# A graph network kernel: row products over all 128 rows, and a shortened, reordered last step of each attention pass

**Profile.** The page is one execution under the profiler, slowest core; times in us unless marked ns, Lnnn a source line. Parts: engine busy times, 40 slices in busy tenths (PEclk is TensorE's granted clock), DMA queues, the critical chain, the costliest instruction groups (busy, mean ns, idle before and its releaser), DMA issues. The chain is left out here.

```text
span 6581.3 us, 173175 instructions
## 1 busy us (share of the span) xinstructions
PE 5717.0 (87%) x44274; PEld 3493.6 (53%) x44274; DVE 5192.9 (79%) x17757; ACT 1120.9 (17%) x4722; POOL 4548.9 (69%) x4915
## 2 busy tenths in 40 slices
PE   7997888888888888888888888888888888888887
PEld 5775555555555556555555555556555545555554
DVE  6557888888888887888888888887887878788877
ACT  3222111111111112111111111112111111111111
POOL 1223777777777775777777777775777777777775
PEclk9997888888888886888888888887888888888887
DMA  4553333333333333333333333333433333333333
GB/s 127 159 158 106 98 98 99 98 98 100 98 98 98 98 98 98 100 98 100 97 98 99 98 98 98 98 98 94 105 98 99 97 98 98 98 98 98 101 97 79
DMA packets 711040, 669.46 MB, mean 102 GB/s; under 512 B 395804, under 2 KB 532958, under 8 KB 710990
## 3 DMA queue, kind: packets, MB, share of 16 engines
q0 software_dynamic: 155168, 307.34, 19.0%
q1 hardware_dynamic: 526730, 308.56, 17.4%
q10 hardware_dynamic: 29092, 52.97, 2.6%
HBM read 646.47 MB, written 21.78 MB: 102 GB/s over the span
## 5 line engine op out<-in xcount | busy, mean ns | idle before, releaser
L1818 POOL DMA_INDIRECT Gall<-KV,sdn x4647 | 4412.3, 949 | 1446.1 <-issue 1372.0
L1115 PE MATMUL pG<-KVS,oh 128*128 128x512 f32 (+1 forms) x5226 | 2956.0, 721 | 25.6 <-DVE lm L835 6.4
L1115 PEld LDWEIGHTS pG<-KVS,oh 128*128 128x128 f32 x5226 | 1195.1, 240 | 1398.5 <-issue 1383.6
L1149 ACT ACTIVATE vals<-dd 128x16 f32<-128x16 f32 (+1 forms) x606 | 131.7, 217 | 3988.9 <-DVE dd L960 3940.6
L1103 PE MATMUL pY<-O,vals 128*66 128x42 f32 (+1 forms) x10576 | 755.6, 233 | 0.0
L882 DVE TENSOR_TENSOR kj<-Gall,pE 128x512 f32<-128x512 f32 x603 | 407.7, 676 | 402.4 <-DMA Gall<-KV,sdn 377.3
L1103 PEld LDWEIGHTS pY<-O,vals 128*66 128x66 f32 (+1 forms) x10576 | 683.2, 139 | 47.0 <-ACT vals L1157 35.2
L1088 PE MATMUL pY<-fw,Ob 128*42 128x6 bf16 (+1 forms) x4800 | 211.5, 166 | 457.7 <-DVE cr L933 456.8
L1036 PE MATMUL pE<-bd,ea 64*128 64x128 f32 x4848 | 472.5, 317 | 14.8 <-PEq L1400 13.4
L870 DVE SCALAR_TENSOR_TENSOR oh<-kb,prow,pM 128x512 f32<-128x512 int16 (+1 forms) x606 | 472.3, 779 | 15.4 <-DMA kb<-K 13.7
L896 DVE TENSOR_REDUCE al<-kj 128x16 f32<-128x512 f32 (+1 forms) x603 | 414.3, 687 | 20.8
(11 more groups left out here) (243 smaller groups left out, 6654.7 us busy)
## 6 DMA issues: line engine op xcount, KB each, us to landing
db<-D SPq DMA_DIRECT2D x606, 256.0 KB, 3.7
ea<-in_ea SPq DMA_DIRECT2D x606, 128.0 KB
Gall<-KV,sdn POOLq DMA_INDIRECT x4647
db<-D ACTq DMA_DIRECT2D x202, 256.0 KB, 3.6
qw<-QT SPq DMA_DIRECT2D x1818, 5.2 KB
dr<-in_dr SPq DMA_DIRECT2D x1212, 4.0 KB
ea<-in_ea SPq DMA_DIRECT2D x202, 64.0 KB, 3.5
sdn<-in_sdn SPq DMA_DIRECT2D x606, 12.0 KB
```

The lines of the kernel that those rows point to most:

```text
L1115: p = e.matmul(pG[:, 0:128 * m], oh[s.slot][:, n, :], KVS[:, 4 * q:4 * q + m, :].rearrange("p t c -> p (t c)"), start=k == 0 and n == 0, s ...
L1818: e.indirect_dma_start(G[u][:, j, :], None, kvtab, bass.IndirectOffsetOnAxis(ap=sdn[u][:, j:j + 1], axis=0)).then_inc(s_g[u], 16)
```

**Old kernel.**

- median of 3 runs: 6577.28 us
- the profiled execution: its own time, its span: 6583.01 us, 6581.3 us
- PE (TensorE matmul) busy: 5717.0 us (87%)
- DVE (VectorE) busy: 5192.9 us (79%)
- POOL (GpSimd) busy: 4548.9 us (69%), of it 4412.3 us in 4647 gathers
- POOL idle ahead of gathers: 1446.1 us, 1372.0 us of it "issue"
- ACT (ScalarE) busy: 1120.9 us (17%)
- mean granted TensorE clock: 0.854
- DMA: 669.46 MB, 102 GB/s

**Task.**

```python
h = relu(layernorm(x));  x = x + relu(segment_mean(relu([h[dst], ea16] @ W1 + b1)) + h @ Wres + bres)
h = relu(layernorm(x))
for l in range(3):                        # heads 2, 2, 1; 64 channels in all
    q, k, v = h @ Wq + bq, h @ Wk + bk, h @ Wv + bv
    e = ea32 @ We
    alpha = sum(q[dst] * (k[src] + e), -1) / sqrt(C)
    a = exp(alpha - segment_max(alpha, dst)[dst]);  a = a / (segment_sum(a, dst)[dst] + 1e-16)
    h = segment_sum(a * (v[src] + e), dst) + h @ Ws + bs      # prelu after l = 0 and 1
x = x + h
```

**Change tried.**

`hT` and `wn` get 128 partitions. Rows 65 to 127 of `wn` are zero by a memset on GpSimd, ahead of which the weight loads wait; rows 64 to 127 of `hT` are written by ScalarE from a column of the identity (one in row 64, zero below it). The products name `hT[:, ...]` and `wn[:, ...]`, so their text does not change, and they now take 128 rows. The last block of a pass holds 426 edges, so `tail` is 4 tiles: the drain gathers, adds, multiplies, reduces, weighs and sums 4 tiles of it in place of 8, and its row select falls away. The drain's order is new on VectorE and TensorE, and its four sums go to four PSUM banks in place of two.

```diff
-    hT = sb("hT", [65, NCOL])
+    hT = sb("hT", [128, NCOL])
-    wn = sb("wn", [65, 4, 256])
+    wn = sb("wn", [128, 4, 256])
+        self.tail = max(1, min(T, -(-(e - (self.blocks - 1) * BE) // 128)))
...
+        e.memset(wn[:, :, :], 0.0).then_inc(su_G, 1)           # pool_setup
+        e.wait_ge(su_G, pSG["wn0"])                            # sync_setup, ahead of the weight loads
-        e.wait_ge(su_G, pSG["ones"])
-        e.activation(hT[64:65, :], ones[64:65, 0:1].to_broadcast([1, NCOL]), ACT.Copy).then_inc(su_A, 1)
+        e.wait_ge(su_G, pSG["ident"])
+        e.activation(hT[64:128, :], ident[64:128, 64:65].to_broadcast([64, NCOL]), ACT.Copy).then_inc(su_A, 1)
...
-        nV = place(["sel0", "fhi1", "fm1", "flo1", "cr1", "d1_2", "d_2", "flag0", "vals2", "facc3", "acc3",
-                    "X1", "Mhi1", "Mm1", "Mlo1", "df1", "O0", "d1_1", "d_1", "kj0", "prod0", "alpha0", "vals1",
-                    "scan0", "facc2", "acc2", "fhi0", "fm0", "flo0", "cr0", "vj0",
-                    "X0", "Mhi0", "Mm0", "Mlo0", "df0", "d1_0", "d_0", "half0", "vals0",
-                    "facc1", "acc1", "facc0", "acc0"])
-        nP = place(["Fb1", "q0", "agg3", "Mn1", "Me1", "agg2", "aT0", "Fb0", "Mn0", "Me0", "agg1", "fac0", "agg0"])
+        TAIL = z.tail
+        HT = -(-TAIL // 4)
+        TT = 4 * HT
+        nV = place(["sel0", "kj0", "vj0", "flag0", "fhi1", "fm1", "flo1", "cr1", "prod0", "alpha0", "d1_2", "d_2",
+                    "X1", "Mhi1", "Mm1", "Mlo1", "df1", "scan0", "vals2", "O0", "cr0", "d1_1", "d_1",
+                    "fhi0", "fm0", "flo0", "vals1", "X0", "Mhi0", "Mm0", "Mlo0", "df0", "facc3", "acc3",
+                    "d1_0", "d_0", "vals0", "facc2", "acc2", "facc1", "acc1", "facc0", "acc0"])
+        nP = place(["Fb1", "q0", "Mn1", "aT0", "agg3", "Me1", "Fb0", "Mn0", "agg2", "Me0", "agg1", "fac0", "agg0"])
+        bank = {3: pG, 2: pE[2], 1: pE[0], 0: pE[1]}
+        fac_at = {k: bank[k][0:66, 64:65] for k in (3, 2, 1)}
...
+            e.wait_ge(s_g[s0.slot], s0.times(16 * (T - 1), 16 * (min(TAIL, T - 1) + full)))
+            if TAIL == T:
+                v_sel(e, s0, dV, 1)
+            else:
+                e.sem_inc(dV, 1)
+            e.tensor_tensor(kj[:, 0:TT, :]..., G[s0.slot][:, 0:TT, 0:64]..., pEtiles[s0.slot][:, 0:HT], ALU.add)
+            e.tensor_tensor(vj[s0.slot][:, 0:TT, :]..., G[s0.slot][:, 0:TT, 64:128]..., pEtiles[s0.slot][:, 0:HT], ALU.add)
...
+            for j in range(TT - 1):
+                e.matmul(bank[0][0:AR, 0:W], vals[s0.slot][:, j, 0:AR], O[s0.slot][:, j, :], start=j == 0, stop=False)
...
-        def gathers(e, s):
+        def gathers(e, s, tiles=T):
-            for j in range(T - 1 if picks(s) else T):
+            for j in range(min(tiles, T - 1) if picks(s) else tiles):
...
-            with e.Fori(AHEAD, n) as i:
+            with e.Fori(AHEAD, n - 1) as i:
                 for c in range(3 + z.peel, 6 + z.peel):
                     gathers(e, At(i, c))
+            for c in range(z.peel, 2 + z.peel):
+                gathers(e, At(n, c))
+            gathers(e, At(n, 2 + z.peel), TAIL)
```

More of the change, by code:

```diff
@@ L231, in build @@
     pSP = place(["t0", "d0", "t1", "d1", "f0", "s0", "s1", "g0", "g1"])
-    pSG = place(["ident0", "cmat0", "e00", "ones", "ident", "cmat", "e0", "row", "iota"])
+    pSG = place(["ident0", "cmat0", "e00", "ones", "wn0", "ident", "cmat", "e0", "row", "iota"])
     idle = float(z.idle)
@@ L1000, in v_sum @@
             return e.tensor_tensor(c, c, out[0:AR, 0:W], ALU.add)
[L1002 to L1007, removed]
         def v_acc(e, s):
@@ L1173, in vector_drain @@
             after(e, "V", "scan", s1)
-            v_sel(e, s0, dV, 1)
+            full = first_pick // 3
+            e.wait_ge(s_g[s0.slot], s0.times(16 * (T - 1), 16 * (min(TAIL, T - 1) + full)))
+            if TAIL == T:
+                v_sel(e, s0, dV, 1)
+                e.wait_ge(dV, nV["sel0"])
+            else:
+                e.sem_inc(dV, 1)
+            e.tensor_tensor(kj[:, 0:TT, :].rearrange("p (h x j) c -> p h x j c", h=HT, x=2),
+                            G[s0.slot][:, 0:TT, 0:64].rearrange("p (h x j) c -> p h x j c", h=HT, x=2),
+                            pEtiles[s0.slot][:, 0:HT], ALU.add).then_inc(dV, 1)
+            e.tensor_tensor(vj[s0.slot][:, 0:TT, :].rearrange("p (h x j) c -> p h x j c", h=HT, x=2),
+                            G[s0.slot][:, 0:TT, 64:128].rearrange("p (h x j) c -> p h x j c", h=HT, x=2),
+                            pEtiles[s0.slot][:, 0:HT], ALU.add).then_inc(dV, 1)
+            e.wait_ge(dA, nA["tb0"])
+            flags(e, s0).then_inc(dV, 1)
             e.wait_ge(dP, nP["Fb1"])
@@ L1180, in vector_drain @@
             v_cr(e, s1).then_inc(dV, 1)
+            e.wait_ge(dV, nV["kj0"])
+            e.wait_ge(dP, nP["q0"])
+            e.tensor_tensor(kj[:, 0:TT, :], kj[:, 0:TT, :],
+                            pQ[:, 0:64 * TT].rearrange("p (j c) -> p j c", c=64), ALU.mult).then_inc(dV, 1)
+            e.wait_ge(dV, nV["prod0"])
+            e.tensor_reduce(al[s0.slot][:, 0:H * T].rearrange("p (h j) -> p j h", h=H)[:, 0:TT, :],
+                            kj[:, 0:TT, :].rearrange("p j (h c) -> p j h c", h=H), AX.X, ALU.add).then_inc(dV, 1)
             v_d1(e, s2).then_inc(dV, 1)
@@ L1183, in vector_drain @@
             minus(e).then_inc(dV, 1)
-            e.wait_ge(dA, nA["tb0"])
-            flags(e, s0).then_inc(dV, 1)
+            e.wait_ge(dP, nP["Mn1"])
+            maxima(e, s1, "1")
+            e.wait_ge(dV, nV["flag0"])
+            e.wait_ge(dP, nP["aT0"])
+            e.tensor_tensor_scan(Fs[0:H * T, :], flg[s0.slot][0:H * T, :], pAT[0:H * T, :], -BIG,
+                                 ALU.add, ALU.max).then_inc(dV, 1)
             e.wait_ge(dA, nA["w2"])
@@ L1188, in vector_drain @@
             e.wait_ge(dP, nP["agg3"])
[L1189 to L1193, removed]
             one_hot(e, s0).then_inc(dV, 1)
             e.wait_ge(dP, nP["Me1"])
+            v_cr(e, s0).then_inc(dV, 1)
             v_d1(e, s1).then_inc(dV, 1)
@@ L1198, in vector_drain @@
             minus(e).then_inc(dV, 1)
[L1199 to L1217, removed]
             e.wait_ge(dP, nP["Fb0"])
@@ L1222, in vector_drain @@
             split_flo(e, s0).then_inc(dV, 1)
-            v_cr(e, s0).then_inc(dV, 1)
-            v_vj(e, s0).then_inc(dV, 1)
+            e.wait_ge(dA, nA["w1"])
+            weigh(e, s1).then_inc(dV, 1)
             e.wait_ge(dP, nP["Mn0"])
@@ L1227, in vector_drain @@
             maxima(e, s0, "0")
+            v_facc(e, s3, fac_at[3], preset=True).then_inc(dV, 1)
+            e.wait_ge(dV, nV["facc3"])
+            v_sum(e, s3, bank[3]).then_inc(dV, 1)
             e.wait_ge(dP, nP["Me0"])
@@ L1232, in vector_drain @@
             e.wait_ge(dA, nA["w0"])
-            v_half(e, s0, 0).then_inc(dV, 1)
-            v_half(e, s0, 1).then_inc(dV, 1)
+            weigh_tail(e, s0).then_inc(dV, 1)
+            e.wait_ge(dP, nP["agg2"])
+            e.wait_ge(dV, nV["acc3"])
+            v_facc(e, s2, fac_at[2], preset=True).then_inc(dV, 1)
+            e.wait_ge(dV, nV["facc2"])
+            v_sum(e, s2, bank[2]).then_inc(dV, 1)
             e.wait_ge(dP, nP["agg1"])
-            v_facc(e, s1, preset=True).then_inc(dV, 1)
+            e.wait_ge(dV, nV["acc2"])
+            v_facc(e, s1, fac_at[1], preset=True).then_inc(dV, 1)
             e.wait_ge(dV, nV["facc1"])
-            v_sum(e, s1, pG).then_inc(dV, 1)
+            v_sum(e, s1, bank[1]).then_inc(dV, 1)
             e.wait_ge(dV, nV["acc1"])
@@ L1243, in vector_drain, with weigh_tail @@
             e.wait_ge(dP, nP["agg0"])
-            v_sum(e, s0, pQ).then_inc(dV, 1)
+            v_sum(e, s0, bank[0]).then_inc(dV, 1)
             e.wait_ge(dV, nV["acc0"])
             hold(e)
+        def weigh_tail(e, s):
+            u = s.slot
+            return e.tensor_tensor(
+                vals[u][:, 0:TT, 0:64].rearrange("p j (h c) -> p j h c", h=H),
+                vj[u][:, 0:TT, :].rearrange("p j (h c) -> p j h c", h=H),
+                vals[u][:, 0:TT, 64:64 + H].unsqueeze(3).to_broadcast([128, TT, H, C]), ALU.mult)
         def split_flo(e, s):
@@ L1291, in tensor_drain @@
             e.transpose(pFb[:, 0:H * T], Fs[0:H * T, :], ident[0:H * T, 0:H * T]).then_inc(dP, 1)
-            for j in range(T - 1):
+            for j in range(TT - 1):
                 p_q(e, s0, j)
[L1294 to L1300, removed]
+            p_q(e, s0, TT - 1).then_inc(dP, 1)
+            if TAIL == T:
+                e.wait_ge(dV, nV["sel0"])
+                hold(e)
+            p_fac(e, s3, fac_at[3])
+            for j in range(4):
+                p_agg(e, s3, j, bank[3])
             p_Mc(e, s1)
@@ L1306, in tensor_drain @@
             maxes(e, s1).then_inc(dP, 1)
+            e.wait_ge(dV, nV["alpha0"])
+            hold(e)
+            e.transpose(pAT[0:H * T, :], al[s0.slot][:, 0:H * T], ident[:, :]).then_inc(dP, 1)
+            for j in range(4, T - 1):
```

(32 more changed lines are left out.)

**Predicted.** GpSimd's gathers were taken to bound each pass, so only its two ends could gain: 10.5 us from the drains plus 13 us from the node phases minus 1 us for the memset, 22.5 us, giving 6555 us, range 6546 to 6568 us.

**Outcome.** Change in run time: -0.4%.

The changed kernel takes 6552.17 us (median, 6551.5 to 6553.32), the kernel before in the same comparison 6577.39 us: 25.2 us less, a ratio of 0.996 with a 95% interval of 0.995 to 0.9971. The predicted time was 6555 us, the range 6546 to 6568 us.

The account below looks back on a forecast made before the run.

Parts of the forecast that it names:

- GpSimd sets the pace of a pass, so gains inside the loop are worth nothing.: Inside an attention pass: GpSimd issues 1549 gathers, one every 1.25 us, hardly waiting, so TensorE or VectorE gains there are worth nothing.
- 128-row products raise the clock some microseconds into end0 and end1.: Node phases: TensorE, full at 1.2 GHz through 35 us of 65-row work in end1, gets a higher clock with 128-row products.
- A chunk is then bound by VectorE at 2.08 us, which gives 5.5 us in each of end0 and end1.: Node phases: about 10 chunks gain 0.5 us each; with a shorter end of the last products, 5.5 us per phase.
- 2 us in mean_end.: Node phase mean_end: the 128-row products were to save 2 us, part of 13 us for the node phases.
- Queries end some 10 us earlier, but gathers do not wait for them.: Node phases: the queries finish some 10 us sooner, with no gain counted since gathers do not wait for them.
- VectorE is nearly full in the drain; half-sized operations, no row select, and sums that no longer wait for each other's bank: 3.5 us a pass, drain near 13.5 us.: Last scan to last sum, 17.1 us: half-sized operations save about 1.6 us, no row select about 2 us; 10.5 us over three passes.
- The three gathers fewer are not on the path, as those rows landed long before their use.: Last block of each pass: dropping three gathers was to gain nothing, as their rows landed long before use.
- The memset costs up to 1 us at the start.: Kernel start: the memset was to cost up to 1 us, taken off the sum of gains.
- The strongest way to no gain: the clock stays at half, and GpSimd stalls on leaving its loop one turn earlier, 4 us a pass.: Node phases and drain: half clock, last block's maxima behind waits of their own, GpSimd stalling; about 6580 us, no separate chance.

**Why the prediction was right, and where it was not.**

The changed kernel takes 6552.17 us against 6577.39 us, 25.2 us less. Two causes add up, each at one end of an attention pass. The 128-row k and v products bring TensorE to its full clock in end0 and end1 (the node phases ahead of the second and third attention pass, 13 chunks of nodes each), so the k and v table lands sooner and the gathers start sooner: with the 128-row products alone the kernel took 12.8 us less. And the last block of each pass is worked in 4 tiles in place of 8 in the drain, the code that finishes a pass after its loop: with the new drain and shorter gathers alone it took 10.3 us less, and the 4 tiles carry this, not the new order.

**"GpSimd sets the pace of a pass, so gains inside the loop are worth nothing."** The pace is right. Before and after, a pass issues its gathers every 1.25 us from first to last (1941.6 us for 1549, 1936.1 us for 1546). The change gained at the two ends: when the first gather starts and how long the kernel runs on after the loop. That a gain inside the loop is worth nothing was not tried.

**"128-row products raise the clock some microseconds into end0 and end1."** Right. In end1 the first 128-row products began at 4540.89 us at half clock, 1.2 GHz (1.91 us a chunk), and those that began at 4545.91 us took 1.06 us. In the kernel before TensorE was busy for 28.00 of 28.00 us in end0 (2563 to 2591 us) at a granted clock of 0.50, and with everything else new but 65 rows it was so for 22.00 of 22.00 us. So TensorE's busy time does not decide it here; the rows of the operands do, though the added rows are zeros and change no result. The Trainium skill, page "TensorE: Matmul & The Clock Gate", Part 1, says that the clock is set "based on how busy the PE has been recently". By busy time alone the 65-row stage should have risen; the trace disagrees, and the measurement decides.

The wider products cost nothing: at the full clock a chunk of 8 instructions takes 1.06 us with 65 rows and with 128, and 1.91 us each at half clock. The Trainium skill, page "TensorE: Matmul & The Clock Gate", section "LDWEIGHTS (loading the stationary operand)", says that a load's time depends on its columns and not on the contraction rows, so that 32 rows cost what 128 do. The traces agree: in end1 one weight load took 333 ns at half clock and 192 ns at the full clock in the median, with 65 rows and with 128.

**"A chunk is then bound by VectorE at 2.08 us, which gives 5.5 us in each of end0 and end1."** Right: 2.08 us from fold to fold in the changed kernel, and 5.3 and 5.2 us less from the first clear to the first gather (4.8 and 4.7 us with the 128-row products alone). A doubled clock gives 0.5 us on a chunk of 2.57 us and no more, since VectorE's fold (its work on the sums of one chunk) is just behind it.

**"2 us in mean_end."** (The node phase ahead of the first attention pass.) Not shown. The profile of the changed kernel has 1.7 us less, but with the 128-row products alone mean_end took 61.04 us against 61.22 us before, and with 65-row products and the new drain 59.99 us. So the 128 rows gave 0.2 us in one pair of traces, and 0.5 us in the other (59.99 against 59.51 us); a second trace of the changed kernel had 58.79 us. This is well below the term and not clear of how the phase varies by itself.

**"Queries end some 10 us earlier, but gathers do not wait for them."** The first half is right: from the start of end1 they end after 46.4 us, before after 56.8 us. With 65 rows put back in the query products alone the kernel took 6551.62 us, so their width is worth nothing; but those ended only 0.9 us later, so late queries as such were not tried.

**"VectorE is nearly full in the drain; half-sized operations, no row select, and sums that no longer wait for each other's bank: 3.5 us a pass, drain near 13.5 us."** The size is right (3.7, 3.9 and 4.2 us less; 13.19 to 13.36 us left). That VectorE was nearly full is not: it was busy for 12.17 of 16.87 us in the first drain, and idle for 1.52 us right behind the scan. The first two sources hold, and they are work taken from VectorE: it was busy for 3.2 to 3.4 us less in each drain. The third gave little: the idle time fell by 0.3 to 0.9 us. The new order and the four banks with the last block in 8 tiles gave no gain over the old drain with the same products (6564.72 against 6563.22 us; drains of 17.97 against 17.44 us in the mean). The 4 tiles in the old order gave 3.4 us a pass by themselves. Order and banks add between nothing and 0.8 us a pass.

**"The three gathers fewer are not on the path, as those rows landed long before their use."** This holds for the old order, where the last block's `kj` comes 7.5 us after the scan, and fails for the new one. There the last block is taken first, and with 7 gathers VectorE is idle for 2.33 us, until the last of them has landed. With 4, the last is issued 6.5 us before the scan of the first pass in place of 1.8 us, and VectorE is idle for 1.73 us, without waiting for a gather. So the shorter gathers are worth about 0.6 us in the first and third pass and 1.25 us in the second. The prediction judged the gathers by the old place of their reader, and the reader moved.

**"The memset costs up to 1 us at the start."** It takes 0.97 us on GpSimd, but the first transpose of the first node phase began at 37.13 us against 37.50 us before. In all traces it began between 37.13 and 37.63 us, with the memset and without it, so no cost shows on the path.

**"The strongest way to no gain: the clock stays at half, and GpSimd stalls on leaving its loop one turn earlier, 4 us a pass."** Neither happened. In the changed kernel no two of the last 30 gathers of a pass started more than 1.46 us apart.

The sum was 10.5 + 13 - 1 = 22.5 us against 25.2 us. By the traces it is 11.7 us for the drains and 10.5 us for end0 and end1. The 3 us that remain are of the size by which executions of one kernel differ, and no run assigns them. The parts are no more exact than that: with the 128-row products alone the trace has 9.7 us less in the three node phases where the time fell by 12.8 us, and with the drain alone 11.6 us less in the drains where it fell by 10.3 us.

**What to carry to other kernels.**

A stage where TensorE is full at a granted clock of 0.5 may have its remedy in the shape of its operands: widening them with zeros to 128 partitions cost no time here and takes a few lines. Then look at what is next behind it, since here half of the doubled speed went to VectorE's fold. And when an order is changed together with an amount of work, judge each wait by the new position of its reader, and measure the two apart: here the amount did it, and the order by itself brought nothing that the runs could show. And look at the idle time ahead of the first operation behind a loop: in every kernel here VectorE stood idle there for 1.5 to 3 us, and the change left that as it was.

**What was not expected of the hardware.**

The granted clock depended on what had run before. With 65 rows put back in the query products alone, those of end1 ran at the full clock for 8 chunks (1.06 to 1.13 us) once 128-row products had brought it there, and were at half clock after TensorE had waited 1.86 us for ScalarE. Then they stayed at 1.91 us for all the chunks that were left, some 8 us, while 128-row products in the same place of the changed kernel, after a wait of 1.94 us, were back at 1.06 us after three chunks. Shorter waits part the two more clearly. In end0 the 65-row products fell to half clock after one of 1.14 us:

```profile
2582.24 1.57 PE L569 MATMUL pQ<-wn,hT 65*128 65x128 f32 x8 [1.14 <-ACT SQ L621]
2583.60 1.92 PE L569 MATMUL pE<-wn,hT 65*128 65x128 f32 x8
```

and the 128-row products of the changed kernel kept the full clock after one of 1.06 us:

```profile
2584.11 1.13 PE L569 MATMUL pQ<-wn,hT 128*128 128x128 f32 x8 [1.06 <-ACT SQ L621]
2585.08 1.06 PE L569 MATMUL pE<-wn,hT 128*128 128x128 f32 x8
```

A second trace of the changed kernel has two more such waits, 1.19 and 1.11 us, and kept the full clock over both. Whether the 65-row products would have fallen without any wait is not shown. So a profile can show a 65-row stage at the full clock and prove nothing on whether it would get there by itself. mean_end is such a case: in the kernel before its 65-row queries ran at a granted clock of 1.00 (584 to 595 us), and the clock had risen just ahead of them, in a run of 128-row transposes (four took 1.06 us at 580.18 us and 0.60 us at 582.02 us).
